# Outer weight rows summed by accumulating DMA, five staging buffers, and two plain float32 chunks in a convolution, attention and expert layer

**Trace summary.** One profiled execution on the slowest core, in us unless ns is written; L12 is line 12 of the kernel. 1 busy time (PEld: TensorE's weight loads), 2 busy tenths in 40 slices (PEclk: granted clock), 3 DMA queues, 4 the chain that ended last, 5 costly groups with the idle time before them and its releaser, 6 DMA issues.

```text
span 235.6 us, 3835 instructions; the slowest of 8 cores (234.2 to 235.6 us)
## 1 busy us (share of the span) xinstructions
PE 220.9 (94%) x1424; PEld 194.3 (82%) x1424; DVE 187.8 (80%) x471; ACT 104.4 (44%) x259; POOL 9.3 (4%) x23
## 2 busy tenths in 40 slices
PE   0999999999998999999999999989999999999990
PEld 0999999998997988888688877758987989899880
DVE  3899989998769983579989989969978678637554
ACT  4313522414335387778799889863102002020000
POOL 2000000000000000300000000200000000000000
PEclk9999999999999999999999999999999999999998
DMA  5992950750669939650221536990000020020022
GB/s 124 285 317 86 277 206 4 266 137 3 200 188 313 340 128 325 127 92 0 66 87 54 206 101 155 223 272 0 3 0 0 0 90 3 0 89 3 0 89 89
DMA packets 9953, 29.14 MB, mean 124 GB/s; under 512 B 1872, under 2 KB 2128, under 8 KB 9936
## 3 DMA queue, kind: packets, MB, share of 16 engines
q1 hardware_dynamic: 9216, 26.68, 36.2%
q0 software_dynamic: 576, 2.10, 5.1%
q10 hardware_dynamic: 144, 0.13, 0.2%
HBM read 26.80 MB, written 2.10 MB: 123 GB/s over the span
## 4 chain that ended last, share of the span: by engine, by line
PE 58%; DVE 22%; issue 8%; ACT 5%; DMA 3%; POOL 1%; POOLq 0%; DVEq 0%; ACTq 0%
PE bank L1043 16%; PE bank L1241 12%; PE bank L1031 10%; PE bank L1146 7%; PE bank L1137 3%; DVE scores_and_probs L769 3%; DVE ffn_w L666 3%; PE bank L1166 2%; DVE x_tile L666 2%; PE bank L1256 2%; DMA weight_stage<-in_conv_w_q 2%; DVE ln_stats L816 2%; ACT scores_and_probs L536 2%; DVE weight_stage L666 2%; PE bank L1204 1%
## 5 line engine op out<-in xcount | busy, mean ns | idle before, releaser
L1241 PE MATMUL bank<-ffn_w,x_T 128*128 128x512 f32 (+4 forms) x288 | 53.2, 341 | 0.0
L1241 PEld LDWEIGHTS bank<-ffn_w,x_T 128*128 128x128 f32 x288 | 46.7, 189 | 4.3
L1043 PE MATMUL bank<-x_split,conv_w_kv 128*128 128x256 f32 x240 | 32.1, 299 | 5.9 <-ACT conv_w_kv L448 5.9
L1043 PEld LDWEIGHTS bank<-x_split,conv_w_kv 128*128 128x128 f32 x240 | 31.5, 207 | 6.0 <-issue 5.9
L1031 PE MATMUL bank<-x_planes_whole,weight_stage 128*128 128x256 f32 x144 | 32.1, 379 | 0.0
L666 DVE TENSOR_TENSOR weight_stage<-weight_stage 128x512 f32<-128x512 f32 (+1 forms) x48 | 26.5, 556 | 4.2 <-DMA weight_stage<-in_conv_w_q 1.0
L1031 PEld LDWEIGHTS bank<-x_planes_whole,weight_stage 128*128 128x128 f32 x144 | 26.9, 190 | 3.4
L536 ACT ACTIVATE scores_and_probs<-scores_and_probs,score_neg_max 128x128 f32<-128x128 f32 x64 | 24.8, 391 | 2.1 <-DVE score_neg_max L774 2.1
L769 DVE CUSTOM_DVE_ANT_0 scores_and_probs<-bank,causal_mask 128x128 f32<-128x128 f32 x64 | 14.7, 285 | 3.9 <-PE bank L1166 3.9
L570 ACT ACTIVATE gate_small<-h_and_gate,gate_small 128x8 f32<-128x8 f32 x4 | 1.2, 302 | 34.3 <-DVE gate_small L853 34.3
L1043 PE MATMUL bank<-x_split,conv_w_q 128*128 128x256 f32 x120 | 15.5, 287 | 0.7 <-DVE conv_w_q L666 0.7
(11 more groups left out here) (100 smaller groups left out, 345.0 us busy)
## 6 DMA issues: line engine op xcount, KB each, us to landing
weight_stage<-in_conv_w_kv SPq DMA_DIRECT2D x7, 768.0 KB, 7.4
weight_stage<-in_ffn_w SPq DMA_DIRECT2D x8, 581.0 KB, 5.0
weight_stage<-in_conv_w_q SPq DMA_DIRECT2D x8, 384.0 KB, 5.0
x_raw<-in_xT SPq DMA_DIRECT2D x8, 257.0 KB, 8.2
x_tile<-in_proj_b SPq DMA_DIRECT2D x4, 512.0 KB, 8.3
x_tile<-in_x POOLq DMA_DIRECT2D x4, 512.0 KB, 6.7
out<-residual_sum SPq DMA_DIRECT2D x7, 256.0 KB, 2.3
weight_stage<-in_wv SPq DMA_DIRECT2D x2, 512.0 KB, 7.0
```

Of the source, the lines that this page charges most:

```text
L1043: last = nc.tensor.matmul(banks[ACC[e][pl // 2]][:, pl % 2 * UQ:(pl % 2 + 1) * UQ], w[:, a, pl, f * P:(f + 1) * P], xs[:, c, b, pl, :], st ...
L1241: mm = nc.tensor.matmul(ps_f[b % 2][n][:, 0:z0 - a0], x1T[:, b % 2, a, kc, :], wf[kc][c][:, a0:z0], start=(kc == 0 and i == 0), stop=(n == ...
```

**Old kernel.**

- Time, median of 2 runs: 238.01 us (237.87 to 238.14)
- Profiled execution: 237.82 us; span of its slowest core 235.6 us
- TensorE busy: 220.9 us (94%)
- VectorE busy: 187.8 us (80%)
- ScalarE busy: 104.4 us (44%)
- DMA: 29.14 MB, mean 124 GB/s

**Reference program.**

```python
x = conv(inputs, conv_w) + conv_b                 # 3 taps, 1024 -> 3*256 channels, float32
q, k, v = split(x, 3)                             # blocks of 128 tokens
qh, kh, vh = (einsum('btd,dhe->bthe', y, w) + b for y, w, b in ...)     # 16 heads of 64
p = softmax(where(causal, qh @ kh.T / 8, -1e9))
x = layernorm(inputs + ((p @ vh) @ wo + bo) @ proj_w + proj_b)
gate = softmax(x @ W_gate.T) - sigmoid(x @ W_thr.T + b_thr) / 8         # 8 experts, rank 16
w = max(gate, 0); w /= sum(w)
out = layernorm(x + x @ W_base.T + b_base + 2 * einsum('ne,ner,eor->no', w, x @ A, B))
```

**Change tried.** In the convolution, row 3 of the staged weights comes with the load as a copy of tap 0 for kv chunks 4 to 7 and all q chunks, and a DMA issued by GpSimd adds tap 2 to it. Two staging buffers are added in the place of the conv results, chunk 4 is split, 11 products of zeros run on TensorE ahead of the first, and chunk 0's last two weight rows are issued by ScalarE. Later parts have some splits, copies and products in another order, other column bounds, and the last norm shared between VectorE and ScalarE.

```diff
-BANKS = ((0, 512), (512, 896), (896, WCOLS))
+BANKS = ((0, 512), (512, 784), (784, WCOLS))
-STAGES = 3
+STAGES = 5
+KV_STAGE = (0, 1, 2, 3, 4, 0, 2, 1)
+ADDED_BY_DMA = [("kv", c) for c in range(4, CC)] + [("q", c) for c in range(CC)]
-PIECES = ((0, 1), (3,), (2,))
+PIECES = ((0, 1), (2, 3))
-WHOLE = (1, 4, 7)
+WHOLE = (1, 7)
-WARM_UP = 0
+WARM_UP = 11
...
-    halves = [(2, 0), (2, 1), (0, 0), (0, 1), (1, 0), (1, 1)]
+    halves = [(0, 0), (0, 1), (2, 0), (2, 1), (1, 0), (1, 1)]
...
+    STAGE_AT = [B_STAGE + 4 * STAGE_COLS * i for i in range(3)] + [B_CS + 4 * STAGE_COLS * i for i in range(2)]
...
-        return ((0, 512), (512, 1024)) if b < BLK - 1 else ((0, 512), (512, 768), (768, 1024))
+        return ((0, 512), (512, 1024)) if b < BLK - 1 else ((0, 640), (640, 1024))
...
-    VECTOR_STEPS = ((("wo", 0), ("wo", 1)), (("f", 0),), (("p", 0),), (("p", 1), ("b", 0)), (("f", 1),), (("f", 2),))
+    VECTOR_STEPS = ((("wo", 0),), (("wo", 1),), (("f", 0), ("p", 0)), (("p", 1), ("b", 0)), (("f", 1),), ())
...
# SyncE: loads
-            dst = raw(n)[:, 0:TAPS, :] if kind in ("kv", "q") else raw(n)
+            rows = TAPS + 1 if JOBS[n] in ADDED_BY_DMA else TAPS
+            dst = raw(n)[:, 0:rows, :] if kind in ("kv", "q") else raw(n)
...
-        for row in range(1, TAPS):
-            sp.dma_start(raw(0)[:, row, :], ins["conv_w_kv"][0][:, row, :]).then_inc(first_w_loaded[row - 1], 16)
-        sp.dma_start(raw(0)[:, 0:1, :], ins["conv_w_kv"][0][:, 0:1, :]).then_inc(stage_loaded[PLAN[0][0]], 16)
+        sp.dma_start(raw(0)[:, 1, :], ins["conv_w_kv"][0][:, 1, :]).then_inc(first_w_loaded[0], 16)
+        sp.wait_ge(first_w_loaded[0], 16)
# GpSimd, ahead of its other transfers, for each job of ADDED_BY_DMA
+            wait_loaded(pool, n)
+            nc.gpsimd.dma_start(raw(n)[:, 3, :], ins["conv_w_" + kind][c][:, 2, :],
+                                accum_op=ALU.add).then_inc(summed_by_dma[n], 16)
# ScalarE: start, and the end
+        act.wait_ge(x_loaded[0], 16)
+        nc.scalar.dma_start(raw(0)[:, 2, :], ins["conv_w_kv"][0][:, 2, :]).then_inc(first_w_loaded[1], 16)
+        nc.scalar.dma_start(raw(0)[:, 0:1, :], ins["conv_w_kv"][0][:, 0:1, :]).then_inc(stage_loaded[PLAN[0][0]], 16)
...
+        nc.scalar.activation(res[1][:, last], res[1][:, last], ACT.Identity, scale=rstd[:, 2 * BLK - 1:2 * BLK],
+                             bias=last_shift[:]).then_inc(last_out_ready, 1)
# VectorE: weight sums, conv results, order
-            dve.wait_ge(w_sum, CONV_COUNT[n])
+            if n in summed_by_dma:
+                dve.wait_ge(summed_by_dma[n], 16)
+            else:
+                dve.wait_ge(w_sum, SUM_COUNT[n])
...
-            sum_w(n)
+            if n not in summed_by_dma:
+                sum_w(n)
...
-            tt(t[:, 2, :], t[:, 0, :], t[:, 1, :], ALU.add)
-            tt(t[:, 3, :], t[:, 0, :], t[:, 1, :], ALU.subtract).then_inc(sd_ready, 1)
+            tt(t[:, 1:3, :], t[:, 0:1, :].broadcast_to([P, 2, UQ]), t[:, 1:3, :], ALU.add).then_inc(sd_ready, 1)
...
-            tt(y[:, 0, :], t[:, 2, :], m[:, 0:UQ], ALU.add)
-            tt(y[:, 1, :], t[:, 3, :], m[:, UQ:ST], ALU.subtract).then_inc(y_ready, 1)
+            tt(y, t[:, 1:3, :], m[:].rearrange("p (k n) -> p k n", k=2), ALU.add).then_inc(y_ready, 1)
...
+        split_lo(JOB["f", 2])
+        heads_out(HP - 1)
         split_lo(JOB["f", 3])
-        split_lo(JOB["f", 4])
-        heads_out(HP - 1)
...
# TensorE
-        add_out(HP - 1)
+        for m in range(KC):
+            add_out(HP - 1, halves=(m,))
...
-            early = CC // 2 if b < BLK - 1 else 3
+            early = (6, CC // 2, CC // 2, 3)[b]
# host: the weights' rows are taps 1, 0, 2, 0
-    conv_w = a["L0_attn_conv_w"][[1, 0, 2]].reshape(TAPS, CC, P, 3 * WB).transpose(1, 2, 0, 3)
+    conv_w = a["L0_attn_conv_w"][[1, 0, 2, 0]].reshape(TAPS + 1, CC, P, 3 * WB).transpose(1, 2, 0, 3)
```

More of the change, by code:

```diff
@@ L75, in stage_plan @@
         if kind == "kv":
-            slot = (c % STAGES, None)
-            before = n - STAGES if n >= STAGES else None
+            slot = (KV_STAGE[c], None)
+            before = max((i for i in range(c) if KV_STAGE[i] == KV_STAGE[c]), default=None)
         elif kind in ("wk", "wq"):
@@ L84, in stage_plan @@
             line = lines.get(slot)
-            before = line[-1] if line else max(i for i in range(CC) if i % STAGES == slot[0])
+            before = line[-1] if line else max(i for i in range(CC) if KV_STAGE[i] == slot[0])
         line = lines.setdefault(slot, [])
@@ L129, in emit @@
     w_q = [at(f"conv_w_q{i}", [P, 2, PLANES, QW], F32R, SLOT_AT[(2, 0)[i // 2]] + 8192 * (i % 2)) for i in range(Q_UNITS)]
-    stage = [at(f"weight_stage{i}", [P, STAGE_COLS], F32, B_STAGE + 4 * STAGE_COLS * i) for i in range(STAGES)]
+    STAGE_AT = [B_STAGE + 4 * STAGE_COLS * i for i in range(3)] + [B_CS + 4 * STAGE_COLS * i for i in range(2)]
+    stage = [at(f"weight_stage{i}", [P, STAGE_COLS], F32, STAGE_AT[i]) for i in range(STAGES)]
     stage_wk = [at(f"wk_stage{i}", [P, HE], F32, B_XS + 16384 + 4096 * i) for i in range(2)]
@@ L133, in emit @@
     planes = [at(f"x_planes{i}", [P, PLANES, UQ], F32, B_XP + 4096 * i) for i in range(2)]
-    xraws = at("x_raw", [P, XRING, 2, UQ + 1], F32, B_XP + 8192)
-    xraw = [xraws[:, i] for i in range(XRING)]
+    XCOLS = 2 * (UQ + 1)
+    xraws = at("x_raw", [P, XRING * XCOLS], F32, B_XP + 8192)
+    xraw = [xraws[:, i * XCOLS:(i + 1) * XCOLS] for i in range(XRING)]
     halves = [at(f"conv_sums{i}", [P, 4, UQ], F32, B_EV + 4096 * i) for i in range(2)]
@@ L177, in emit @@
     conv_b, bq, bk, bo = small("conv_bias", 3 * KC), small("q_bias", HP), small("k_bias", HP), small("o_bias", KC)
-    table, bt = small("table_load", 2), small("thr_b", 2)
+    table, bt, last_shift = small("table_load", 2), small("thr_b", 2), small("last_shift", 1)
     top, ntop = small("score_max", 4 * BLK), small("score_neg_max", 4 * BLK)
@@ L230, in emit @@
     w_sum, w_mixed = sem("conv_w_summed"), sem("conv_w_mixed")
+    summed_by_dma = {JOB[job]: sem(f"{job[0]}{job[1]}_outer_rows_added") for job in ADDED_BY_DMA}
     hi_done = sem("weights_hi")
@@ L257, in emit @@
     res2_ready, out_ready = sem("res2_ready"), sem("out_ready")
+    shift_ready, last_out_ready = sem("last_shift_ready"), sem("last_out_part_ready")
     stored = [sem(f"out_stored{i}") for i in range(2)]
@@ L264, in emit @@
     CONV_COUNT = {n: i + 1 for i, n in enumerate(CONV_JOBS)}
+    SUM_COUNT = {n: i + 1 for i, n in enumerate(n for n in CONV_JOBS if JOBS[n] not in ADDED_BY_DMA)}
     def raw(n):
@@ L351, in load_x @@
                 sp.wait_ge(x_mixed, c - XRING)
-            sp.dma_start(xraw[c % XRING], ins["xT"][c]).then_inc(x_loaded[c % XRING], 16)
+            sp.dma_start(xraw[c % XRING].rearrange("p (k n) -> p k n", k=2), ins["xT"][c]).then_inc(x_loaded[c % XRING], 16)
         def load_job(n):
@@ L365, in load_job @@
             src = {"kv": "conv_w_kv", "q": "conv_w_q", "f": "ffn_w", "p": "proj_w"}.get(kind, kind)
-            dst = raw(n)[:, 0:TAPS, :] if kind in ("kv", "q") else raw(n)
-            sp.dma_start(dst, ins["lora_b"] if kind == "b" else ins[src][i]).then_inc(stage_loaded[slot], 16)
+            rows = TAPS + 1 if JOBS[n] in ADDED_BY_DMA else TAPS
+            dst = raw(n)[:, 0:rows, :] if kind in ("kv", "q") else raw(n)
+            given = ins["lora_b"] if kind == "b" else ins[src][i][:, 0:rows, :] if kind in ("kv", "q") else ins[src][i]
+            sp.dma_start(dst, given).then_inc(stage_loaded[slot], 16)
         def load_tile_bias(b):
@@ L403, in _ @@
         for b in range(BLK):
-            for h in range(2):
+            for h in range(1 if b == BLK - 1 else 2):
                 sp.wait_ge(out_ready, 2 * b + h + 1)
@@ L407, in _, with add_outer_rows @@
                 sp.dma_start(out[b][:, cols], res[b % 2][:, cols]).then_inc(stored[b % 2], 16)
-        sp.wait_ge(stored[0], 32 * (BLK // 2))
-        sp.wait_ge(stored[1], 32 * (BLK // 2) + 16)
+        for i in range(2):
+            sp.wait_ge(stored[i], 32 * (BLK // 2))
     @block.gpsimd
     def _(pool):
+        def add_outer_rows(n):
+            kind, c = JOBS[n]
+            wait_loaded(pool, n)
+            nc.gpsimd.dma_start(raw(n)[:, 3, :], ins["conv_w_" + kind][c][:, 2, :],
+                                accum_op=ALU.add).then_inc(summed_by_dma[n], 16)
         def add_tile(b):
@@ L432, in _ @@
                                 pattern=[[-1, P]], channel_multiplier=1).then_inc(masks, 1)
+        for job in ADDED_BY_DMA:
+            add_outer_rows(JOB[job])
         for b in range(BLK):
@@ L513, in evacuate @@
             nc.scalar.activation(halves[e % 2][:, 0, :], bank[:, 0:UQ], ACT.Identity, scale=0.5, bias=conv_b[:, f:f + 1])
-            copy(halves[e % 2][:, 1, :], bank[:, UQ:ST], 0.5).then_inc(evac, 1)
+            copy(halves[e % 2][:, 1, :], bank[:, UQ:ST], 0.5)
+            copy(halves[e % 2][:, 2, :], bank[:, UQ:ST], -0.5).then_inc(evac, 1)
         def split_c(e):
```

(53 more changed lines are left out.)

**Outcome.** The edit cost 7.1% of the run time.

| | before | after |
|---|---|---|
| Time, median | 238.01 us (10 runs, 237.2 to 238.7) | 255.79 us (11 runs, 252.2 to 257.3) |
| Ratio | | 1.071 (95% interval 1.066 to 1.075): slower |
| Span of the profiled execution | 235.6 us | 252.2 us |
| TensorE busy | 220.9 us (94%) | 228.2 us (90%) |
| VectorE busy | 187.8 us | 185.1 us |

The account below looks back on a forecast made before the run. TensorE was taken to bound the convolution, VectorE second. Kv sweep about 2 us, q sweep 0.6 and perhaps half of 0.67, later parts 0.8, some 0.8 more if waits go: together 4.5 us, giving 233.5 us, range 231.2 to 236.8.

Parts of the forecast that it names:

- pure relief of VectorE: Convolution, kv chunks 4 to 7: VectorE gets back one of three weight sums, 2.21/3 or 0.74 us, on each.
- its sum: Whole kernel: gains in kv sweep, q sweep and later parts, some 0.8 us more if waits go; together 4.5 us.
- The other side: Strongest way to a slower kernel: q4 to q7 each come late, 240 us; slower by over 2% given 0.05.
- The sentence on the strongest adverse way: q sweep: q4 loads only after chunk 7, its added row follows, perhaps taking 6.7 us; q4 to q7 late, 240 us.
- 1.5 to 2 us were to be won in chunk 0: Kv sweep's start: warm-up and weight rows by two queues win 1.5 to 2 us of chunk 0's extra 2.66.
- slow at a granted clock of 1.00: First kv chunk before the change: 8.42 us where an equal one took 5.76, at the same granted clock.
- The saving of 1.15 us on TensorE: Kv sweep, chunk 4: three rounded passes instead of plain float32, 5.76 us instead of 6.91.
- the 0.6 and half of 0.67: q sweep: 0.6 us from chunk 4's split, and perhaps half of TensorE's 0.67 us wait.
- the 0.8 and the further 0.8: Later parts: 0.8 us for reorderings and the shared last norm; some 0.8 us more if each wait goes.

**Why the prediction was wrong.**

**The main cause, which the sum left out.** The prediction booked the added rows as a pure relief of VectorE, 0.74 us for each of chunks 4 to 7, and its sum put no time on when a row summed by DMA would be there. That step failed. The rows added by DMA carry most of the loss: with VectorE making all sums and the rest as changed, the kernel took 242.7 us, against 254.2 for the changed kernel and 237.8 for the one before in the same group of runs. That is 11.5 of 16.4 us. The sum of chunk 4 of the kv sweep was ready 26.5 us after its load was issued, 14.3 for the load, 0.3 to the issue of the add and 11.9 for the add, and TensorE stood idle for 7.3 us; before chunk 4 of the q sweep (q4) it stood for 5.0.

**Why the row is late.** A load and its add follow one another, and both share the engines with the loads that the five buffers allow early. With the loads of chunks 6 and 7 held back, chunk 4's add took 6.2 us and the gap fell to 1.0, on a chip with a lower clock where the changed kernel with only the old order of its first loads had 11.5 and 5.0. The loads crowd each other even without an add: with VectorE making all sums and the five buffers kept, the seven kv loads of 768 KB landed in 12.7 us in the median, where in the kernel before they took 7.4 with three buffers. That the buffers do this is argued; the adds were not run with three. The Trainium skill, "DMA: Bandwidth & Descriptors", Issuing engines are not separate DMA queues, says that transfers issued by different engines interleave on the same 16; the trace agrees, as the add of GpSimd sped up when loads of SyncE were held, and the DMA share was 1.01 while TensorE waited for it. With the second transfer overwriting instead of adding the kernel took 249.9 us, so about 7.2 us belong to having such a transfer at all, with the longer load that goes with it, and about 4.3 to the adding.

**The other side was seen, but in the wrong place and too small.** The sentence on the strongest adverse way had the mechanism for q4, a second transfer of about 6.7 us behind a load that can't start before chunk 7 is done; q4's add took 6.85. That nearness is partly luck: the 6.7 us were of adds four times as large, and the eight q adds took 4.6 in the median. It gave 240 us because it looked only at q4 to q7. Chunk 4 of the kv sweep, first of the added ones, has no lead either: its buffer is free from the start, but its load was issued only at 15.37 us, behind an input load that waited for VectorE to mix chunk 1 (done at 14.98), and its sum was there at 41.9, when TensorE had reached the chunk at 36.1. And the sentence had no price for the slow products after an idle stretch, 4.5 us in all at granted clocks of 0.50 to 0.73.

**The start.** By the new order of the first loads and 11 products of zeros 1.5 to 2 us were to be won in chunk 0; 1.5 us were lost, as chunk 1's products begin at 15.70 us and not at 14.16. The loads of the first rows became a chain, the first product came at 7.25 us instead of 5.90, and the 11 warm-up products ended 1.97 us before it: the granted clock from 7.25 to 9.55 was 0.59. The prediction took chunk 0 of the kernel before to be slow at a granted clock of 1.00, and this reading is doubtful: from 5.90 to 8.00 us 10 products took 2.10 us there, no faster than the 12 in 2.30 at 0.59 in the changed kernel, while from 12 us on 21 took 2.30. So TensorE's pace may have been the lower one in both starts, whatever the record of the clock says; no run tested it. With chunk 0's rows issued in the old order, on a chip with a lower clock, the first chunk was only 0.6 us earlier, so how much of this loss is the order of issue and how much the traffic of the five buffers stays open. The adds are not behind it, as the first was issued at 30 us and without them chunk 1 began later still, at 17.27 us on the slowest core.

**Chunk 4's split.** The saving of 1.15 us on TensorE was read rightly, but VectorE can't pay for it without the adds: a split chunk costs it 6.8 us (20.57 to 27.38 us in the kernel without adds) and TensorE 5.76. That the 4.9 us by which this kernel is still slower than the one before come from this limit and the late start is read from its trace; they were not taken apart by runs.

**What held.** The q sweep without adds took 25.0 us (63.73 to 88.72) against 25.9, the 0.6 and half of 0.67 that were forecast; in the changed kernel itself it took about 32. The later parts won 1.5 us in the changed kernel, about the 0.8 and the further 0.8 that the sum allowed.

**What to carry to other kernels.**

Moving a cheap sum from a busy engine to a DMA replaces 0.7 us of work by a second transfer that can't start before the first has landed; price it as latency, load plus add, at the traffic of that very stretch, and take it only where the data is wanted that much later. More staging buffers let loads that nobody needs yet share the engines with the critical transfer: here its add took 11.5 to 11.9 us beside two such loads and 6.2 without them. When TensorE is starved, add what its clock loses after the gap: here 2.0 us behind a gap of 7.3 and 2.5 behind one of 5.0.

**What the runs showed of the hardware.**

- Four accumulating transfers, 1.05 MB in all, took 34.4% of 16 engines over 22 us (31.4% in another execution), the same transfers without adding 19.2%, in 576 and 320 packets.
- A 1 MB load issued among others took 14.3 us to land, while the queues moved 274 GB/s in all (12 to 30 us).
- On one chip the kernel before took 251.0 us, elsewhere 237.8 to 238.0; in the runs on it the granted clock was about 0.8 to 0.9 in the convolution. So a change must be compared on one chip only.
